# Four-layer graph network: the aggregation stage with mixing ahead of the gates, one 128-row gate product per block, gate banks of its own and all roots behind the tanh

## What was changed

- Sums: VectorE no longer waits for the chunk's root; PE waits for it before the second half of the transposes, the half that holds it.
- Order on PE: the third chunk is transposed ahead of the first output, its mixing ahead of all gates. ScalarE's and VectorE's orders follow.
- Gates: the transposed output goes into rows 64 to 127 of `T2`, beside x, and one 128-row float32 product with `Wgate` (zeros where a part takes no input) makes all four parts; a bf16 product of 96 rows with three bf16 parts of the bias in rows 0, 32 and 64 comes ahead of it in the same bank. The gates have four banks of their own (`l3`, `hist`).
- Normalisation: squares and their sums of chunks 0 and 1 move to ScalarE (`square_sums`), the roots of chunks 0 and 1 become one behind all tanh, scaling and splitting follow for all three chunks. Two activations whose result nobody reads are added: a Sqrt ahead of the second edge loop, a Sigmoid behind `copy_out(0)`.
- Convolution: four early blocks, their first eight terms at the first split; SP loads the fourth and fifth tile once the last output is summed.
- Bias rows are loaded and prepared ahead of the second edge loop; one memset goes, four come.

The diff, cut to its core:

```diff
-        Wih = sb("Wih", [C + 1, 3 * C])
-        Whh = sb("Whh", [C + 1, 3 * C])
+        Wgate = sb("Wgate", [P, 4 * C])
+        gate_bias = sb("gate_bias", [96, 4 * C], BF16)
+        onesB = sb("onesB", [96, P], BF16)
+        gate_rows = at(13300, 1, 2, 3 * C)
+        bias_row, bias_rest, bias_mid = at(13700, 1, 4 * C), at(13300, 1, 4 * C), at(13956, 1, 2 * C, dt=BF16)
...
-        FIRST = 3
+        MM_AGG = [MM_MLP[0] - 7 + k for k in (0, 2, 4)]
+        GATED = (0, 4, 8, len(PAIRS))
+        SPREAD = 5
+        FIRST = 4
...
+        gate_banks = [l3[:, 0], l3[:, 1], l3[:, 2], hist[:]]
...
-                    if s == FIRST:
-                        sp.wait_ge(x_done, X2)
+                    if s == 3:
+                        sp.wait_ge(sums_done, OUT + 2)
...
+                    if h:
+                        pe.wait_ge(act_r, SPREAD + c + 1)
...
-            def gate_products(c):
-                pe.wait_ge(tp_evac, ring["tp"])
-                pe.wait_ge(mm_evac, ring["mm"])
-                for pair in CHUNK_PAIRS[c]:
-                    parts = []
-                    for j, b in enumerate(pair):
-                        o = 4 * C * j
-                        xb, ob = T2[0:C + 1, cols(b)], T1[0:C + 1, cols(b)]
-                        parts += [(P, (o, o + 2 * C), [(xb, Whh[:, 0:2 * C]), (ob, Wih[:, 0:2 * C])]),
-                                  (P, (o + 2 * C, o + 3 * C), [(ob, Wih[:, 2 * C:])]),
-                                  (P, (o + 3 * C, o + 4 * C), [(xb, Whh[:, 2 * C:])])]
-                    product_group(parts)
+            def gate_products(c, copied):
+                pe.wait_ge(tp_evac, copied)
+                for k in range(GATED[c], GATED[c + 1]):
+                    if k >= 4:
+                        pe.wait_ge(gate_used, k - 3)
+                    bank = gate_banks[k % 4]
+                    for j, b in enumerate(PAIRS[k]):
+                        pe.matmul(bank[:, 4 * C * j:4 * C * (j + 1)], onesB[:], gate_bias[:], start=True, stop=False)
+                        last = pe.matmul(bank[:, 4 * C * j:4 * C * (j + 1)], T2[:, cols(b)], Wgate[:],
+                                         start=False, stop=True)
+                    last.then_inc(gate_full, 1)
 
             transpose_sums(0)
-            mix_sums(0)
+            mix_sums(0, ring["tp"])
             transpose_sums(1)
-            mix_sums(1)
+            mix_sums(1, ring["tp"])
+            transpose_sums(2)
+            summed = ring["tp"]
             transpose_out(0)
-            gate_products(0)
-            transpose_sums(2)
-            mix_sums(2)
+            outs = [ring["tp"]]
+            mix_sums(2, summed)
             transpose_out(1)
-            gate_products(1)
+            outs.append(ring["tp"])
+            gate_products(0, outs[0])
             transpose_out(2)
-            gate_products(2)
+            outs.append(ring["tp"])
+            gate_products(1, outs[1])
+            gate_products(2, outs[2])
+            pe.wait_ge(gate_used, len(PAIRS))
...
+                    pe.wait_ge(parts_ready, 1)
+                    for b in range(FIRST):
+                        conv_begin(0, b)
+                        conv_terms(0, b, 0, 8)
                     pe.wait_ge(parts_ready, 2)
                     for b in range(FIRST):
-                        conv_begin(0, b)
-                        conv_terms(0, b, 0, 16)
+                        conv_terms(0, b, 8, 16)
                     pe.wait_ge(parts_ready, 3)
                     for b in range(FIRST):
...
-            for t, k in ((Wih, "ih"), (Whh, "hh")):
-                w(t[0:C], a["L1_gnn_W" + k])
-                w(t[C:C + 1], row(a["L1_gnn_b" + k]))
+            w(Wgate[0:C, 0:2 * C], a["L1_gnn_Whh"][:, 0:2 * C])
+            w(Wgate[0:C, 3 * C:], a["L1_gnn_Whh"][:, 2 * C:])
+            w(Wgate[C:, 0:3 * C], a["L1_gnn_Wih"])
...
+            for j, k in enumerate(("ih", "hh")):
+                act.dma_start(gate_rows[:, j], row(a["L1_gnn_b" + k])).then_inc(gate_rows_in, 16)
+
             asked()
             act.activation(S(LOGD_), S(LOGD_), ACT.Ln, bias=ones[:, 0:1]).then_inc(act_r, 1)
+            act.activation(unread[:], epsb[:], ACT.Sqrt)
...
+            def square_sums(c):
+                asked()
+                for b in range(CHUNKS[c][0][0], CHUNKS[c][-1][-1] + 1):
+                    act.activation(gates[c][:, b - CHUNKS[c][0][0], 0:C], xN[:, b], ACT.Square,
+                                   accum_out=S(VAR_)[:, b:b + 1])
+                act.drain().then_inc(act_r, 1)
...
             chunk_std(2)
+            copy_sums(2)
             copy_out(0)
+            act.activation(unread[:], epsb[:], ACT.Sigmoid)
+            copy_out(1)
             act.wait_ge(sums_done, AGG + 2)
             take_gates(0, 0, 4)
+            copy_out(2)
+            take_gates(1, 0, 2)
             chunk_tanh(0)
-            copy_sums(2)
-            copy_out(1)
-            take_gates(1, 0, 2)
-            std(0, 8)
             take_gates(1, 2, 4)
-            copy_out(2)
+            take_gates(2, 0, 2)
             chunk_tanh(1)
-            take_gates(2, 0, 2)
-            std(8, 16)
             take_gates(2, 2, 5)
+            square_sums(0)
             chunk_tanh(2)
+            square_sums(1)
+            std(0, 16)
             std(16, 25)
...
+            dve.memset(Wgate[0:C, 2 * C:3 * C], 0.0)
+            dve.memset(Wgate[C:, 3 * C:], 0.0)
+            dve.memset(gate_bias[:], 0.0)
+            dve.memset(onesB[:], 1.0)
...
+            dve.wait_ge(gate_rows_in, 32)
+            tt(bias_row[:, 0:2 * C], gate_rows[:, 0, 0:2 * C], gate_rows[:, 1, 0:2 * C], ALU.add)
+            dve.tensor_copy(bias_row[:, 2 * C:].rearrange("p (t c) -> p t c", t=2), gate_rows[:, :, 2 * C:])
+            d()
+            dve.tensor_copy(gate_bias[0:1], bias_row)
+            d()
+            tt(bias_rest, bias_row, gate_bias[0:1], ALU.subtract)
+            d()
+            dve.tensor_copy(gate_bias[32:33], bias_rest)
+            dve.tensor_copy(bias_mid, bias_rest)
+            d()
+            tt(bias_rest, bias_rest, bias_mid, ALU.subtract)
+            d()
+            dve.tensor_copy(gate_bias[64:65], bias_rest)
...
-            dve.memset(T1[C:C + 1], 1.0)
...
-                dve.wait_ge(act_r, ring["q"])
...
+            def ask_for():
+                d().then_inc(act_q, 1)
+                ring["q"] += 1
+                return ring["q"]
+
             def candidate_of(c):
                 s, n = range_of(c)
                 gate = lambda k: gates[c][:, 0:n, k * C:(k + 1) * C]
-                dve.wait_ge(mm_evac, MM_GRU[c] + len(CHUNK_PAIRS[c]))
+                dve.wait_ge(gate_used, GATED[c + 1])
                 tt(sR[:, s], gate(0), gate(3), ALU.mult)
                 d()
                 tt(sR[:, s], sR[:, s], gate(2), ALU.add)
-                ask(d())
-
-            def state_of(c):
+                return ask_for()
+
+            def state_of(c, tanh):
                 s, n = range_of(c)
                 gate = lambda k: gates[c][:, 0:n, k * C:(k + 1) * C]
+                mu = S(MU_)[:, s]
+                dve.wait_ge(act_r, tanh)
                 tt(gate(0), x1R[:, s], sR[:, s], ALU.subtract)
                 d()
                 tt(gate(0), gate(0), gate(1), ALU.mult)
@@ -2289,7 +2340,19 @@
                 d()
                 tt(sR[:, s], gate(0), x1R[:, s], ALU.add)
                 d()
-                layernorm(xN, sR, s.start, s.stop, scrC)
+                red_(mu, sR[:, s], X_AXIS, ALU.add)
+                d()
+                ts(mu, mu, 1.0 / C, None, op0=ALU.mult)
+                d()
+                tt(xN[:, s], sR[:, s], bc(mu, C), ALU.subtract)
+
+            def scale_state(c):
+                s, n = range_of(c)
+                std = S(STD_)[:, s]
+                dve.reciprocal(std, std)
+                d()
+                tt(xN[:, s], xN[:, s], bc(std, C), ALU.mult)
+                d()
 
             def split(parts, src, rest):
 
@@ -2308,16 +2371,28 @@
             ts(totI[:, 2:3], l3[:, 2, 0:1], float(E), None, op0=ALU.is_lt)
             for c in range(3):
                 sums_of(c)
-            out_of(0)
-            out_of(1)
-            candidate_of(0)
-            out_of(2)
+            for c in range(3):
+                out_of(c)
             reset_loop()
             ring["mm"] = MM_MLP[0]
+            tanh = [candidate_of(0), candidate_of(1)]
+            state_of(0, tanh[0])
+            ask_for()
+            tanh.append(candidate_of(2))
+            state_of(1, tanh[1])
+            ask_for()
+            early_std = ask_for()
+            state_of(2, tanh[2])
+            d()
+            s, n = range_of(2)
+            tt(scrC, xN[:, s], xN[:, s], ALU.mult)
+            d()
+            red_(S(VAR_)[:, s], scrC, X_AXIS, ALU.add)
+            late_std = ask_for()
             for c in range(3):
-                if c:
-                    candidate_of(c)
-                state_of(c)
```

(6 more changed lines are left out.)

24 lines of the change are left out of this document (11 added, 13 removed).

## The computation

```
m = x @ W;  h = concat(ew*m[dst], ew*m[src], ew*(ea @ We + be)) @ Wpre + bpre        # per edge
mean, mn, mx = mean, min and max of h over the edges into a node
std = sqrt(relu(mean(h*h) - mean*mean) + 1e-5)
agg = concat(mean, mn, mx, std)                                                      # 256 per node
o2 = agg*(logd/avg_log);  o3 = o2*(avg_log/logd)
out = concat(m, agg, o2, o3) @ Wpost + bpost
gi = out @ Wih + bih;  gh = x @ Whh + bhh                                            # 192 each
r = sigmoid(ir + hr);  z = sigmoid(iz + hz);  n = tanh(i_n + r * h_n)
x = layernorm(x + (1 - z) * n + z * x)
```

## Where the time went without the edit

| | us |
|---|---|
| median of 3 runs (lowest to highest) | 2839.73 (2839.11 to 2842.17) |
| profiled execution | 2844.6 |
| its span in the trace | 2842.8 |
| busy: PE, DVE, ACT, POOL | 1425.1, 2072.2, 1214.8, 1779.8 |
| mean granted TensorE clock | 0.602 of full speed |

### Its profile

How to read it: one execution, slowest core, us unless ns; L and a number is a source line. 1 busy time by engine, 2 the same in 40 slices (tenths; PEclk the granted TensorE clock), 3 DMA queues, 4 the chain that set the end, 5 groups by cost and what they waited for, 6 DMA issues and landing times.

```text
span 2842.8 us, 30745 instructions
## 1 busy us (share of the span) xinstructions
PE 1425.1 (50%) x4575; PEld 609.9 (21%) x4583; DVE 2072.2 (73%) x3688; ACT 1214.8 (43%) x3258; POOL 1779.8 (63%) x1794
## 2 busy tenths in 40 slices
PE   2225555666645454435444444444333422389994
PEld 1101111121111111113211111111111100287552
DVE  6857777887766667677688888888677877844376
ACT  0013344343434344443355566656555555431222
POOL 3457777776677777771577777767777777203012
PEclk7556666566556666565555555555555555569996
DMA  5232222222222222230222222222212211108430
GB/s 137 58 84 65 63 63 68 62 59 63 57 69 65 69 67 70 70 71 22 52 60 57 62 59 59 62 65 58 59 47 60 56 30 31 46 1 303 140 110 7
DMA packets 133278, 192.18 MB, mean 68 GB/s; under 512 B 71759, under 2 KB 87588, under 8 KB 133056
## 3 DMA queue, kind: packets, MB, share of 16 engines
q0 software_dynamic: 57424, 91.61, 14.9%
q1 hardware_dynamic: 47604, 70.70, 7.9%
q10 hardware_dynamic: 28189, 29.18, 3.0%
HBM read 148.38 MB, written 39.84 MB: 66 GB/s over the span
## 4 chain that ended last, share of the span: by engine, by line
issue 23%; DVE 22%; POOL 16%; PE 16%; DVEq 9%; ACT 6%; DMA 5%; POOLq 2%; ACTq 0%; SPq 0%
POOL arena L589 15%; PE mm L775 4%; ACT arena L1418 4%; DVE red L2076 3%; PE l L835 3%; DVE red L2187 3%; DVE arena L2062 2%; DMA arena<-kv_tab,rec 2%; PE hist L1005 2%; DVE score L2042 2%; DVEq L2075 2%; PE mm L927 2%; PE tp L1005 2%; DMA arena<-b_tab,lin 2%; DVE T L2033 1%
## 5 line engine op out<-in xcount | busy, mean ns | idle before, releaser
L589 POOL DMA_INDIRECT arena<-b_tab,lin x815 | 810.7, 995 | 292.0 <-issue 269.0
L589 POOL DMA_INDIRECT arena<-kv_tab,rec x815 | 813.5, 998 | 278.7 <-issue 229.6
L835 PE MATMUL l<-arena,identB 128*128 128x512 bf16 x990 | 407.9, 580 | 489.0 <-DVE arena L2062 441.1
L1418 ACT ACTIVATE arena<-arena,lin 128x64 f32<-128x64 f32 x1984 | 479.6, 333 | 0.0
L2187 DVE TENSOR_REDUCE red<-arena 128x128 f32<-128x2048 f32 x189 | 459.6, 2486 | 13.7 <-issue 12.8
L927 PE MATMUL mm<-Wshared,eaT 48*128 48x512 f32 x248 | 234.2, 1097 | 401.9 <-ACT eaT L1412 390.9
L2062 DVE TENSOR_SCALAR arena<-arena,digit 128x512 bf16<-128x512 int16 x744 | 257.8, 415 | 56.3 <-PE l L835 42.9
L857 PE MATMUL hist<-arena,oh_lo 125*128 125x225 bf16 x400 | 170.6, 583 | 234.5 <-DVE arena L2033 234.5
L835 PEld LDWEIGHTS l<-arena,identB 128*128 128x128 bf16 x996 | 114.0, 128 | 774.8 <-DVE arena L2062 548.7
L1415 ACT ACTIVATE arena<-arena 128x1024 f32<-128x1024 f32 x62 | 65.6, 1057 | 434.0 <-DVE arena L2210 434.0
L1332 ACT ACTIVATE T<-arena,negcode 128x512 f32<-128x512 int16 x248 | 164.6, 711 | 164.3 <-issue 164.3
(11 more groups left out here) (408 smaller groups left out, 2412.7 us busy)
## 6 DMA issues: line engine op xcount, KB each, us to landing
arena<-at_tab SPq DMA_DIRECT2D x50, 800.0 KB, 4.5
at_tab<-T ACTq DMA_DIRECT2D x25, 800.0 KB, 3.5
arena<-kv_tab,rec POOLq DMA_INDIRECT x815
arena<-b_tab,lin POOLq DMA_INDIRECT x815, 2.5
at_pack<-arena SPq DMA_DIRECT2D x25, 256.0 KB
T<-at_pack SPq DMA_DIRECT2D x25, 256.0 KB
lin_tab<-lin ACTq DMA_DIRECT2D x62, 64.0 KB, 1.6
lin<-lin_tab SPq DMA_DIRECT2D x62, 56.0 KB
```

The lines of the kernel that those rows point to most:

```text
L589: return pool.indirect_dma_start(dst, None, table, offs(ap=index, axis=0))
L835: last = pe.matmul(l3[:, 0, :], identB[:], hot[:, j], start=False, stop=True, skip_group_check=True)
L1418: last = act.activation(dst[:, s], hh[u][:, s, 0:C], ACT.Identity, bias=bias[:, s:s + 1])
```

## Measured

Run time went down by 0.84%.

The changed kernel takes 2815.63 us (median of 4 runs, 2815.39 to 2816.59), the kernel before, on the same chip, 2839.42 us (4 runs, 2836.83 to 2842.17): ratio 0.9916, 95% interval 0.9903 to 0.9928. The forecast was 2814, with a range of 2810 to 2828. The profiled run of after took 2816.6 us, its span is 2814.7 us.

The account below looks back on a forecast made before the run. In the changed stage PE bounds almost throughout, with slow-clocked gate products, then VectorE. Stage 22.2 plus heads 3.7 gives 25.9 us off the profiled 2844.6, 2818.7; that run lies 4.9 above the median, so 2814, range 2810 to 2828.

Parts of the forecast that it names:

- every later load hangs on a finished block as before: Convolution tile loads after the fourth and fifth: still start when a block finishes, so no time was added for them.
- from there PE works without a gap: Convolutions from the first block without a head start: PE runs 57 us gapless, so stage savings reach the end undiminished.
- PE waiting for loads after the heads: Convolution after its early blocks: listed as a sign that the forecast was wrong; no size given.
- T: Rival: clock falls during 4.5 us of transposes before chunk 2's mixing, costing 3.8 us, total 2818; chance 0.17.
- G: Rival: clock falls during the new gate products; 14 to 17 us gained, 2824; chance 0.15 shared with S's fast form.
- L: Rival: clock is low throughout the aggregation stage; only 1 to 4 us gained, 2837; chance 0.08.
- the product fills all 128 rows: Gate products: reason given for expecting the high clock, hence 0.55 us per block, bounds 0.55 and 1.74.
- S: Rival: gate products' weight loads no longer hide; 8 us at 2.4 GHz, 2822, or 2862 at low clock (chance 0.03).
- 22.2: Aggregation stage up to VectorE's last split: PE's last wait ends at 2541.75 instead of 2563.96, 22.2 us earlier.
- the three covered edits: Dropped loop memset and early root and sigmoid table loads: hidden beside other work, worth nothing; memset bounds 0 to 2.7.
- The heads' 3.7 us: Early convolution blocks: last 36 passes take 3.0 us against 6.67, saving 3.7 us, bounds 0.7 and 3.7.
- PE is busy from 2532.1: Convolution heads from the first split: PE stays busy, so the last 36 passes were put at 0.082 us each.

Follow-up runs that it names:

- e1_rows65: Changed kernel with the gates' float32 product using 65 of the 128 rows, bias product kept: 2814.17 us, ratio to before 0.9914.
- e10_alone65: Changed kernel with one 65-row, 256-column product for a block's gates and no bias product: 2814.62 us, ratio to before 0.9918.
- e6_four65: Changed kernel with a block's gates as four float32 products of 65 rows, the old form, no bias product: 2837.73 us, ratio to before 0.9999.
- e7_four128: Changed kernel with a block's gates as four float32 products of 128 rows, no bias product: 2821.27 us, ratio to before 0.9944.
- e11_order: Changed kernel with VectorE doing state 0 between candidates 0 and 1, first tanh ahead of the second chunk's gates: 2811.03 us, ratio to before 0.9910.
- e5_best: Changed kernel with VectorE doing state 0 between candidates 0 and 1, first tanh earlier, and GpSimd's count gathers earlier: 2811.75 us, ratio to before 0.9907.
- e12_held: Changed kernel with GpSimd's count gathers earlier and its relation-weight copy held until the third chunk is split: 2816.73 us, ratio to before 0.9924.
- e2_roots: Changed kernel with squares back on VectorE and each chunk's root, scaling and split before the next chunk's state: 2818.45 us, ratio to before 0.9931.
- e4_covered: Changed kernel with the loop's memset back and the early Sqrt and Sigmoid table loads removed: 2817.02 us, ratio to before 0.9929.
- e3_heads: Changed kernel with three early convolution blocks instead of four, first 16 terms behind the second part, fourth tile loaded later: 2818.46 us, ratio to before 0.9932.
- e9_counts: Changed kernel with GpSimd's 25 count gathers started when the third chunk's mixed sums are done: 2819.37 us, ratio to before 0.9931.
- e8_order: Changed kernel with the third chunk's transposes and mixing put back behind the first chunk's gates: 2816.73 us, ratio to before 0.9926.

## Review

### Why the prediction was right

**The sum.** At the fifth block it was 1.3 us short (74.09 us behind the first transposes worked out, 75.34 measured), and each term can be read:

| step | worked out | measured in the trace of after |
|---|---|---|
| first transposes to second mixing | 13.44 | 13.76 |
| second mixing | 3.4 | 3.67 (2480.05 to 2483.72) |
| third chunk's and first output's transposes | 4.5 | 4.63 |
| third mixing | 3.8 | 4.02 |
| from there to the last take of the second chunk | 12.2 | 12.15 |
| VectorE to the last split | 33.75 | 34.13 |
| last heads | 3.0 | 2.98 |

The mixing rate is the term that was mis-sized most, by 0.5 us over both mixings: 3.67/32 = 0.115 and 4.02/36 = 0.112 us a pass at 1.00, where I had halved the 1.2 GHz rate of the earlier trace rows to 0.106. VectorE's 0.4 more lie in two gaps that the trace calls issue (0.46 and 0.21). The gates, ScalarE's take of them and the heads came out to 0.05 us.

**The step that failed in a forecast that held: "every later load hangs on a finished block as before", and with it "from there PE works without a gap".** The loads do hang on finished blocks, and that is the point. The sixth tile's load starts when the first block ends. Before, that was a third of the 4.50 us behind 2563.96, some 2565.5, and the sixth block came at 2572.96, 7.5 us later; now 4.7 us lie between 2539.60 and the moment at which PE was ready, 2544.29, and the load takes 5.28. I had listed "PE waiting for loads after the heads" as a sign of an error, and it is one, of 0.6 us. With the 1.3 us above it makes most of the 2.1 us by which the gain, 23.8 us for 25.9, fell short.

**The clock: right in value, wrong in reason.** None of the rivals T, G and L: 1.00 from 2476 to 2512. But the reason I gave, that the product fills all 128 rows, isn't what the runs show. One long product is as good with 65 rows (e1_rows65, e10_alone65). Rows decide only for the old form of four short products (e6_four65 against e7_four128). The new form has length and rows, and would have held the clock with its length alone, of which I said nothing: there I was lucky. G was argued down by the same reason.

T said that the clock falls in the transposes ahead of the third mixing. In 4.63 us of them, with 4 waits of 0.25 us, it stayed at 1.00 (window 2484 to 2488 above). In e11_order it even rose in the first transposes, behind 5.48 us in which PE stood still, and so it did in e5_best, e6_four65 and e12_held (windows of e11_order; the transposes end at 2470.09):

```profile
2466.61:2468.60 1.99, 1.99 (x9) 1.69 (x10) 1.87 (x2) 0.60 (x1) 0.00 (x0) 0.50 0.20 29
2468.60:2470.10 1.50, 1.49 (x8) 1.18 (x8) 1.22 (x4) 1.07 (x2) 0.00 (x0) 0.67 0.77 294
2470.10:2470.78 0.68, 0.00 (x1) 0.00 (x1) 0.68 (x2) 0.68 (x3) 0.00 (x0) 1.00 1.00 414
```

The Trainium skill ("TensorE: Matmul & The Clock Gate", Part 4: PE-mode transpose) says that transposes don't engage the clock; these rows don't agree.

S said that the weight loads come into the open. They don't: taking the bias product away takes a block from 0.545 (e1_rows65) to 0.43 us (e10_alone65), and 0.11 is what its 256 columns cost at the bf16 rate of 0.082 us for 192; nothing is left for its load. The Trainium skill ("TensorE: Matmul & The Clock Gate", Part 3: Packing small matmuls — row/col tiling) has a line ("What overlaps and what doesn't") by which a load runs beside a product only in other row groups, so never beside a full-height one. These runs don't agree with it: with a float32 product over all 128 rows, too, a block takes 0.545 us.

**Roots, heads, covers.** The roots are worth 3.75 us of VectorE (e2_roots), inside the 22.2; the three covered edits cost nothing (e4_covered). The heads' 3.7 us were mostly the clock: the last 36 passes run at 0.083 us now, while the 25 of the next whole block came at 0.082 before too, so what the heads' new form adds by itself is small (e3_heads, 0.5 us at the sixth block). That the clock held was partly luck: I wrote that PE is busy from 2532.1, but it paused 1.79 us ahead of the last heads. Pauses of 1.25 to 2.04 us there kept 1.00 in eight traces; behind 2.18 (e1_rows65), 2.51 (e5_best), 3.88 (e9_counts) and 7.89 us (e2_roots) it stood at 0.50 for a part of the last heads or all of them, and their first 27 passes took 3.38 to 4.50 us instead of 2.40.

**Where the gain lies.** Not a sum of parts: each part of the order, undone by itself, costs 0 to 4 us at the last heads, the products' old form costs all of it, 16.5 us of it by the clock (e6_four65 against e7_four128). In e6_four65 TensorE's gates end 65.5 us behind the first transposes, in the changed kernel 42.4, and whatever VectorE saves in front of them only lengthens its wait.

### What to carry to other kernels

When a stage runs at half clock, change the form of its products first: one long product in place of four short ones of 65 rows was worth some 22 us here, in place of four of 128 rows some 6, each change of order at most 4. A transfer or copy moved earlier takes its successors along: ask what the engine does behind it, and beside whom. And count the time from a fixed point close to the edit: what lay ahead of the stage scattered by 6 us, and the stage's first part still by 1.6, more than most of these parts are worth.

### What the runs showed of the hardware that wasn't expected

- GpSimd's copy of 128x1152 float32 (2.13 us) held up a VectorE float32 subtraction that started 0.09 us behind it: 2.67 us instead of 0.76. In seven other traces it held up a cast of 128x512 from float32 to bf16: 2.94 us instead of 0.43 in the changed kernel.
- Four float32 products of 65 rows lose TensorE's clock in an unbroken row of work, one product of 65 rows and 256 columns keeps it, and so do four products of 128 rows. Which property of the products does it stays open.
- The clock's rise in the first mixing shifts from run to run, and an early rise is often given back: in e11_order the first mixing took 3.84 us instead of 6.22, PE then waited 2.04 us for VectorE, and the second mixing took 5.44 us instead of 3.84 at a clock that had fallen. In e5_best PE waited 1.82 us and the clock held: 3.81 us.
- Behind the same two pauses, of some 0.7 us each, the clock fell to 0.50 for 3 us in e11_order (2603 to 2606), e3_heads and e8_order and stayed at 1.00 in the changed kernel.
